# The tail of a graph layer on one core: result loads moved behind the node-sum gathers, two experts summed on TensorE, gates found in two halves

## The chip, the cores and the metric

The kernel runs on one core of one Trainium2 chip. The metric is device time in microseconds (us) of one execution; the time before is the median of three runs. A core has five engines that run side by side and wait for one another through semaphores: TensorE (PE, matmuls; PEld loads its weights), VectorE (DVE), ScalarE (ACT), GpSimd (POOL, here used for gathers and scatters by index) and SyncE (SP, which issues transfers). All transfers are carried by the core's 16 DMA engines.

## The reference, cut to what matters

The program normalises `x` (3125 rows of 256), adds a graph convolution and a token mixer, and ends with the layer that the change is in: graph attention over 32768 edges gives every row four gates, and the row's result is the sum of four experts weighted with them.

```python
def _forward(x, edge_index, W_gat, att_src, att_dst, b_gat, ln_gamma, ln_beta, W1, b1, W2, b2):
    h = (x_flat @ W_gat).reshape(M, HEADS, NUM_EXPERTS)          # 4 heads, 4 experts
    e = leaky_relu(a_src[src] + a_dst[dst])
    ee = exp(e - segment_max(e, dst)[dst])
    alpha = ee / (segment_sum(ee, dst)[dst] + 1e-16)
    agg = segment_sum(h[src] * alpha[:, :, None], dst) + b_gat
    scores = _layernorm(agg, ln_gamma, ln_beta).reshape(M, HEADS, NUM_EXPERTS).mean(1)
    topk_s, topk_i = top_k(scores, 2)
    w = softmax(topk_s)
    for ei in range(NUM_EXPERTS):
        g = where(topk_i == ei, w, 0.0).sum(-1)
        hh = gelu(x @ W1[ei] + b1[ei])
        out = out + g[..., None] * (hh @ W2[ei] + b2[ei])
x = x + out
```

## The kernel before, in words

The rows stand in T = 25 tiles of 128 nodes; `X[:, t, :]` is tile t. Tiles are taken in groups of four: groups 0 to 5 have four tiles, group 6 (`GROUPS`) has the last one. The order of work on each engine is written out by hand, one block of code per engine; a semaphore wait holds everything behind it on that engine.

*Experts.* TensorE runs `moe(g, tiles)` for the groups in turn: `first(g, e, tiles)` is x @ W1 of expert e (line 958), ScalarE applies the GELU (`gelus`, line 704), `second(g, e, tiles)` is the product with W2 (line 969), and VectorE adds the bias and takes the result out of PSUM (`emit`, line 1568). ScalarE may fill the hidden buffer of expert e only when `second` of expert e - 2 is done. The results of groups 0 to 4 (`KEPT`) go to a DRAM buffer, `y_dram`, because SBUF has no room for them; those of groups 5 and 6 stay in SBUF, in the region XN. Late, when regions RQ, RT and RR are free, SP loads them back with `load_y` (line 383): four transfers of 512 KB, one per expert, for each of five groups. Before the change SP issues groups 2, 3 and 4 as soon as the last expert result is out, then group 0, then group 1 once `corr_ready` is signalled.

*Attention.* The edges, sorted by destination, lie 256 to a partition, and VectorE scans them in seven pieces; the running sums go to a DRAM table, `sums2`. A node's sum is the row at its last edge, which GpSimd gathers (line 568, 25 gathers of 128 rows of 96 bytes into `nodes`). Where a node's edges cross from one partition to the next, a carry is needed: three TensorE products with ones (lines 986, 988) or weights (line 991), with VectorE and one ScalarE exponential (line 731) between them, end in `crow`, and `corr_ready`. GpSimd scatters `crow` into a zeroed DRAM table `corr` (line 567), and ScalarE then loads that table into `carried` (line 733): 3200 pieces of 96 bytes.

*Gates.* VectorE waits for `carried`, merges the self loops into it (`shares_of`, lines 1702 to 1719), waits for all 25 gathers (`nodes_in`), and finds the gates of all 25 tiles (lines 1723 to 1770): merge, division, layer norm, mean over heads, the rank of each expert, softmax over two. ScalarE helps with three exponentials and a square root. The signal is `gates_ready`.

*Combination.* In the order of groups `ORDER`, X gets the sum of gate times result. For the (tile, expert) pairs in `ON_PE` ScalarE makes a diagonal matrix of gates (line 748) and TensorE multiplies it with the result into PSUM (line 1010); the others are one multiply-add each on VectorE (line 1784). Then VectorE adds the PSUM banks to X (line 1789) and SP stores the group. Two sets of PSUM banks and of diagonals alternate: TensorE starts round i when VectorE has added round i - 2 (`gb_added`).

In the names that the profile prints, RR, RQ, RT, RS and XN are big SBUF regions that are reused: RR holds `nodes`, `carried`, `crow` and two loaded groups, RQ two, RT one. "bank" is a PSUM bank.

Of the kernel before, what the change touches and what calls it, by code (L numbers as in the profile page):

```python
# [7 lines left out]
AX = mybir.AxisListType  # L8
# [5 lines left out]
T = 25  # L14
# [20 lines left out]
ON_PE = ((0, 3), (0, 2), (1, 3), (2, 3), (2, 2), (3, 3))  # L35
# [12 lines left out]
ORDER = (5, 2, 3, 4, 0, 1, 6)  # L48
# [107 lines left out]
def build(nc, A, out):  # L156
    with ExitStack() as ctx:
# [114 lines left out]
        diag = [cut(RS, 6 * P * b, 6, P) for b in range(2)]  # L272
# [31 lines left out]
        def results(g, e):  # L304

            if g < KEPT:
# [25 lines left out]
         nodes_in, gate_go, gate_done, ep_done, ehid_out, eo_done, eo_out, gates_ready, diag_ready, gb_done, gb_added, combined, out_done) = (  # L332
# [9 lines left out]
                "nodes_in gate_go gate_done ep_done ehid_out eo_done eo_out gates_ready diag_ready gb_done gb_added combined out_done").split())  # L342
# [4 lines left out]
        recs_back = [sem(f"recs_back{i}") for i in range(2)]  # L347
        slot = [sem(f"slot{i}") for i in range(16)]
# [41 lines left out]
        def _(sp):  # L390
# [74 lines left out]
            for g in (2, 3, 4):  # L465
                load_y(sp, g)
# [16 lines left out]
        def _(gp):  # L483
# [88 lines left out]
        def _(act):  # L572
# [161 lines left out]
            for merge in range(2):  # L734
                act.wait_ge(node_go, merge + 1)
                act.activation(nexp, nexp, ACT.Exp).then_inc(node_done, 1)

            root(6, gstat[:, :, 1], gstat[:, :, 1])
            act.wait_ge(gate_go, 1)
            act.activation(rank[:, :, :], gates[:, :, :], ACT.Exp).then_inc(gate_done, 1)  # L740

            act.wait_ge(gates_ready, 1)
            for i, g in enumerate(ORDER):
                if i >= 2:
                    act.wait_ge(gb_done, i - 1)
                for n, (j, e) in enumerate(ON_PE):
                    if 4 * g + j < T:
                        act.activation(diag[i % 2][:, n, :], ident[:, :], ACT.Copy,
                                       scale=gates[:, 4 * g + j, e:e + 1]).then_inc(diag_ready, 1)


        @block.tensor
        def _(pe):
# [243 lines left out]
            for i, g in enumerate(ORDER):  # L997
# [7 lines left out]
                for n, j, e in some:  # L1005
# [3 lines left out]
                    alone = j % 2 == 1  # L1009
                    last = mm(o, diag[i % 2][:, n, :], results(g, e)[:, j, :], start=(e == 3), stop=(alone or e == 2))  # L1010
# [4 lines left out]
        def _(ve):  # L1015
# [662 lines left out]
            for e in range(NE):  # L1678
                emit(GROUPS, e)
# [3 lines left out]
            edge_rows(DG2, crow[:, 0:GH])  # L1683
            ve.wait_ge(carry_done, 3)
# [3 lines left out]
            ve.sem_inc(carry_go, 1)  # L1688
            ve.wait_ge(esc_done, len(PIECES) + 1)
            tt(weight, weight, M2.unsqueeze(1).to_broadcast([P, GH, P]), ALU.mult).then_inc(carry_go, 1)  # L1690
            ve.wait_ge(carry_done, 4)
# [5 lines left out]
            most = nodes3[:, :, 0:GH]  # L1697
            mine, other = nexp[:, :, 0:GH], nexp[:, :, GH:2 * GH]
            over_experts = lambda times: times.unsqueeze(3).to_broadcast([P, T, GH, NE])

            def shares_of(k, a, b):
                v(tt(most, a, b, ALU.max))
                v.go(tt(mine, a, most, ALU.subtract))
                v(tt(other, b, most, ALU.subtract))
                ve.sem_inc(node_go, 1)
                ve.wait_ge(node_done, k)

            def shrink(part, times):
                v.go(tt(part[:, :, GH:2 * GH], part[:, :, GH:2 * GH], times, ALU.mult))
                v.go(tt(by_head(part[:, :, 2 * GH:ROW2]), by_head(part[:, :, 2 * GH:ROW2]), over_experts(times), ALU.mult))  # L1710

            ve.wait_ge(corr_in, 16)
            shares_of(1, carried[:, :, 0:GH], loop)
            shrink(carried, mine)
            v.go(tt(by_head(nodes2), by_head(HT[:, :, 2 * GH:ROW2]), over_experts(other), ALU.mult))
            v.join()
            v.go(tt(carried[:, :, GH:2 * GH], carried[:, :, GH:2 * GH], other, ALU.add))
            v.go(tt(carried[:, :, 2 * GH:ROW2], carried[:, :, 2 * GH:ROW2], nodes2, ALU.add))
            v(cp(carried[:, :, 0:GH], most))

            ve.wait_ge(nodes_in, 16 * T)
            by_node = lambda row: row.unsqueeze(2).to_broadcast([P, T, GH])
            v(tt(nodes[:, :, 0:GH], nodes[:, :, 0:GH], by_node(reached), ALU.mult))
            v(tt(nodes[:, :, 0:GH], nodes[:, :, 0:GH], by_node(unreached), ALU.add))
            shares_of(2, nodes[:, :, 0:GH], carried[:, :, 0:GH])
            shrink(nodes, mine)
# [83 lines left out]
```

## Time and profile before

| | |
|---|---|
| median of 3 runs | 1680.53 us (1679.24 to 1683.08) |
| the profiled execution | 1680.78 us, span 1678.9 us |
| busy share of the span | PE 74%, PEld 46%, DVE 68%, ACT 29%, POOL 67% |
| instructions | 19164 |
| mean granted TensorE clock | 0.888 of full speed |
| moved by DMA | 109.84 MB, 65 GB/s over the span |

Times in the rows count from the span's start. "Idle before <- releaser" is how long the engine stood still ahead of a row's first instruction, and what ended that. The whole change lies behind 1562 us, where the last scans of the edges end; what comes ahead of that is the same program.

### The profile page before, as it was taken

Reading aid. Unit: us, or ns where it says so; the run is one execution under the profiler, and the core shown is the slowest. Engines: PE = TensorE matmul, PEld = TensorE weight load, DVE = VectorE, ACT = ScalarE, POOL = GpSimd, SP = SyncE. Lnnn points to the kernel's source line nnn. Section 1 sums busy time; section 2 is a strip of 40 time slices with the busy share of each in tenths; the row PEclk is TensorE's granted clock in tenths of the full one; section 3 lists DMA queues with packets and bytes.
Section 4 is the critical chain, followed back from the end, with each engine's and each line's share of the span. In section 5 each row is a group of like instructions: output and inputs, shape, how many; then the busy total and the mean of one; then the engine's idle time right before and its main releaser. Section 6 shows DMA issues by size and latency. Waiting matters only on the chain. (4 is left out here: it accounts for less than half of the span.)

```text
span 1678.9 us, 19164 instructions
## 1 busy us (share of the span) xinstructions
PE 1246.3 (74%) x4652; PEld 776.3 (46%) x4652; DVE 1148.9 (68%) x3562; ACT 486.8 (29%) x958; POOL 1121.7 (67%) x1166
## 2 busy tenths in 40 slices
PE   0007884699999788777677878884699999999505
PEld 0005741255556444444334444563656676666404
DVE  7985446788899689999789999857611323234347
ACT  0003521222221444444434444324321222222212
POOL 2777777777777677777777777750577777777500
PEclk9999965799999779999879999857599999999757
DMA  5001210000000233333333333373012121221542
GB/s 159 8 2 27 64 50 2 2 2 3 3 2 2 79 104 104 104 106 104 105 103 103 105 105 105 106 76 107 12 36 61 47 62 48 62 62 34 153 122 77
DMA packets 98457, 109.84 MB, mean 65 GB/s; under 512 B 41634, under 2 KB 81724, under 8 KB 98364
## 3 DMA queue, kind: packets, MB, share of 16 engines
q0 software_dynamic: 43520, 62.08, 15.8%
q1 hardware_dynamic: 41708, 42.01, 7.7%
q10 hardware_dynamic: 13136, 4.69, 1.1%
q8 instruction: 37, 0.61, 0.2%
q14 instruction: 56, 0.46, 0.1%
HBM read 85.66 MB, written 23.03 MB: 65 GB/s over the span
## 5 line engine op out<-in xcount | busy, mean ns | idle before, releaser
L545 POOL DMA_INDIRECT RT<-table,POSI x440 | 423.5, 962 | 139.5 <-PE bank L904 80.1
L533 POOL DMA_INDIRECT recs<-RS,POSI x392 | 390.1, 995 | 156.0 <-issue 123.7
L904 PE MATMUL bank<-RT 128*128 128x256 f32 x880 | 326.0, 460 | 105.7 <-ACT RT L664 50.8
L664 ACT ACTIVATE RT<-RR,RS 128x128 f32<-128x128 f16 x440 | 229.5, 525 | 328.4 <-PE bank L904 325.1
L559 POOL DMA_INDIRECT RR<-table,SRCSI x256 | 247.5, 967 | 81.3 <-issue 81.3
L904 PEld LDWEIGHTS bank<-RT 128*128 128x128 f32 x880 | 157.7, 213 | 239.3 <-ACT RT L664 146.5
L1321 DVE TENSOR_SCALAR RR<-iota,K,VAL 128x256 f16<-128x256 f16 x516 | 185.9, 360 | 9.4 <-PE bank L866 8.2
L1322 DVE TENSOR_SCALAR RR<-iota,K,KI 128x256 f16<-128x256 f16 x516 | 188.7, 366 | 0.0
L958 PE MATMUL bank<-XN,RQ 128*128 128x512 f32 (+1 forms) x448 | 181.0, 558 | 5.6 <-ACT RT L704 5.2
L969 PE MATMUL bank<-RQ,RT 128*128 128x256 f32 x800 | 176.1, 379 | 0.0
L969 PEld LDWEIGHTS bank<-RQ,RT 128*128 128x128 f32 x800 | 151.8, 190 | 28.2 <-issue 8.6
L958 PEld LDWEIGHTS bank<-XN,RQ 128*128 128x128 f32 x448 | 82.5, 196 | 93.5 <-issue 81.6
L866 PE MATMUL bank<-RR 128*128 128x512 f16 x344 | 121.5, 396 | 5.5 <-DVE RR L1322 4.0
L704 ACT ACTIVATE RT<-bank,eb 128x512 f32<-128x512 f32 (+1 forms) x112 | 71.1, 641 | 186.9 <-PE bank L958 186.6
L1437 DVE TENSOR_TENSOR XN<-XN,bank 128x256 f32 x220 | 90.3, 410 | 27.4 <-PE bank L904 21.5
L1568 DVE TENSOR_TENSOR ring_n<-bank,rowv 128x512 f32<-128x512 f32 x20 | 13.8, 691 | 124.1 <-PE bank L969 124.1
L876 PE MATMUL bank<-RT,RR 128*128 128x512 f32 (+1 forms) x224 | 97.5, 562 | 1.0 <-ACT RT L642 0.9
L1321 DVE TENSOR_SCALAR RT<-iota,K,VAL 128x256 f16<-128x256 f16 x252 | 91.2, 362 | 3.6 <-PE bank L866 2.8
L1322 DVE TENSOR_SCALAR RT<-iota,K,KI 128x256 f16<-128x256 f16 x252 | 93.0, 369 | 0.0
L885 PE MATMUL bank<-RT,RR 128*128 128x256 f32 x400 | 90.6, 380 | 0.6 <-ACT RR L649 0.5
L649 ACT ACTIVATE RR<-bank,fb 128x512 f32<-128x512 f32 (+1 forms) x56 | 35.9, 641 | 187.5 <-PE bank L876 187.2
L885 PEld LDWEIGHTS bank<-RT,RR 128*128 128x128 f32 x400 | 75.5, 190 | 12.0 <-ACT RR L649 1.0
(384 smaller groups left out, 1660.0 us busy)
## 6 DMA issues: line engine op xcount, KB each, us to landing
RT<-table,POSI POOLq DMA_INDIRECT x440, 2.8
recs<-RS,POSI POOLq DMA_INDIRECT x392, 2.1
y_dram<-ring_n SPq DMA_DIRECT2D x20, 256.0 KB, 2.2
y_dram<-ring_t SPq DMA_DIRECT2D x20, 256.0 KB, 2.2
RQ<-in_L_ffn_W SPq DMA_DIRECT2D x2, 2048.0 KB, 11.9
RR<-table,SRCSI POOLq DMA_INDIRECT x256, 2.3
RQ<-y_dram SPq DMA_DIRECT2D x8, 512.0 KB, 7.7
RR<-y_dram SPq DMA_DIRECT2D x8, 512.0 KB, 12.6
```

What stands on the lines that cost most here:

```text
L533: gp.indirect_dma_start(recs, at_index(POSI, c), REC[:, c, :], None).then_inc(scattered[h], 16)
L545: gp.indirect_dma_start(ROWS[j % 16], None, table1, at_index(POSI, j)).then_inc(slot[j % 16], 16)
L559: gp.indirect_dma_start(G[:, c, :], None, table2, at_index(SRCSI, c)).then_inc(rows2_in[h], 16)
L664: act.activation(SW[j % 8], of_chunk[j // BUNCH % 2][:, :, j % BUNCH], ACT.Copy, scale=REC[:, j:j + 1, 2]).then_inc(sw_ready, 1)
L866: mm(B[6][:, :], by_place, rhs[c % RING], start=(c == 0), stop=(c == C2 - 1), skip_group_check=True).then_inc(perm_used, 1)
L876: last = mm(B[2 + m % 2][:, 0:n], W1s[:, k, P * m:P * m + P], H2T[b][:, k, 0:n], start=(k == 0), stop=(k == KT - 1))
L885: last = mm(B[4 + j % 2][:, 0:D], HID[b][:, k, P * j:P * j + P], W2s[:, k, :], start=(k == 0), stop=(k == FM - 1))
L904: mm(B[j // 2 % 4][:, 0:D], SW[j % 8], ROWS[j % 16], start=(j % 2 == 0), stop=(j % 2 == 1)).then_inc(seg_done, 1)
L958: last = mm(B[2 + m % 2][:, 0:n], EW1[:, e, k, P * m:P * m + P], X2T[:, k, g * 512:g * 512 + n], start=(k == 0), stop=(k == KT - 1))
L969: last = mm(B[4 + b][:, D * j:D * j + D], EHID[e % 2][:, k, P * (2 * h + j):P * (2 * h + j) + P], EW2[:, e, k, :], start=(k == 0), stop=(k ...
L1321: ts(rhs[c % RING][:, 0:C2], iota[:, 0:C2], K1[:, c:c + 1], DST_OFF[:, c:c + 1], ALU.is_equal, ALU.mult)
L1322: ts(rhs[c % RING][:, C2:2 * C2], iota[:, 0:C2], K1[:, c:c + 1], SRC_OFF[:, c:c + 1], ALU.is_equal, ALU.mult).then_inc(perm_ready, 1)
```

## The change

Five things are edited:

- *Result loads.* SP waits for both halves of the node-sum gathers ahead of the first `load_y`, and takes the groups in the order 4, 3, 2, 0, 1.
- *Carries.* The last tile's expert products are written out instead of `moe(GROUPS, 1)`: the first carry product stands after two `first`, the second after one more `second` and `first`, the third ahead of the last `second`. VectorE's four `emit` are spread among the carry steps.
- *Gates in two halves.* `HALVES` is tiles 12 to 24, then tiles 0 to 11. GpSimd gathers in that order and places the scatter of `crow` behind nine gathers instead of 16. `find_gates(half)` does for 13 or 12 tiles what was done for 25; one copy is left out, and the comparisons of one expert no longer wait for each other. ScalarE makes the diagonals of the first two groups between the halves.
- *Two experts on TensorE.* `ON_PE` holds experts 3 and 2 of all four tiles of a group: eight products a group instead of six, and eight multiply-adds on VectorE instead of ten. `ORDER` becomes 5, 4, 3, 2, 0, 1, 6.
- *Combination.* It is split into `by_gates` (the multiply-adds) and `from_pe` (the PSUM banks). The first group's `by_gates` comes between the halves, its `from_pe` behind the second.

```diff
-ON_PE = ((0, 3), (0, 2), (1, 3), (2, 3), (2, 2), (3, 3))
+ON_PE = tuple((j, e) for j in range(4) for e in (3, 2))
-ORDER = (5, 2, 3, 4, 0, 1, 6)
+ORDER = (5, 4, 3, 2, 0, 1, 6)
+HALVES = ((12, T), (0, 12))
...
-        diag = [cut(RS, 6 * P * b, 6, P) for b in range(2)]
+        diag = [cut(RS, 8 * P * b, 8, P) for b in range(2)]
...
             sp.wait_ge(eo_out, 2 + 8 * GROUPS + NE)
-            for g in (2, 3, 4):
+            for half, (low_t, high_t) in enumerate(HALVES):
+                sp.wait_ge(nodes_in[half], 16 * (high_t - low_t))
+            for g in (4, 3, 2):
                 load_y(sp, g)
             sp.wait_ge(sums_out, 16 * len(PIECES))
             load_y(sp, 0)
...
-            for t in range(T):
-                if t == 16:
-                    gp.wait_ge(corr_ready, 1)
-                    gp.indirect_dma_start(corr, at_index(corri, 0), crow, None).then_inc(corr_out, 16)
-                gp.indirect_dma_start(nodes[:, t, :], None, sums2, at_index(endi, t)).then_inc(nodes_in, 16)
+            for half, (low_t, high_t) in enumerate(HALVES):
+                for t in range(low_t, high_t):
+                    if t == HALVES[0][0] + 9:
+                        gp.wait_ge(corr_ready, 1)
+                        gp.indirect_dma_start(corr, at_index(corri, 0), crow, None).then_inc(corr_out, 16)
+                    gp.indirect_dma_start(nodes[:, t, :], None, sums2, at_index(endi, t)).then_inc(nodes_in[half], 16)
...
+            for half, (low_t, high_t) in enumerate(HALVES):
+                some = slice(low_t, high_t)
+                act.wait_ge(node_go, 2 + half)
+                act.activation(nexp[:, some, :], nexp[:, some, :], ACT.Exp).then_inc(node_done, 1)
+                root(6 + half, gstat[:, some, 1], gstat[:, some, 1])
+                act.wait_ge(gate_go, half + 1)
+                act.activation(rank[:, some, :], gates[:, some, :], ACT.Exp).then_inc(gate_done, 1)
+                act.wait_ge(gates_ready, half + 1)
+                for i in range(2) if half == 0 else range(2, GROUPS + 1):
+                    diagonal(i)
...
-            moe(GROUPS, 1)
+            first(GROUPS, 0, 1)
+            first(GROUPS, 1, 1)
             pe.wait_ge(carry_go, 2)
             mm(B[6][:, :], ones[:, :], DG.rearrange("p a b -> p (a b)"), start=True, stop=True).then_inc(carry_done, 1)
+            second(GROUPS, 0, 1)
+            first(GROUPS, 2, 1)
             pe.wait_ge(carry_go, 3)
             mm(B[7][:, :], ones[:, :], DG2.rearrange("p a b -> p (a b)"), start=True, stop=True).then_inc(carry_done, 1)
+            second(GROUPS, 1, 1)
+            first(GROUPS, 3, 1)
+            second(GROUPS, 2, 1)
             pe.wait_ge(carry_go, 5)
             for h in range(GH):
                 last = mm(B[1][:, 5 * h:5 * h + 5], weight[:, h, :], small[:, 32 + 5 * h:37 + 5 * h], start=True, stop=True)
             last.then_inc(carry_done, 1)
+            second(GROUPS, 3, 1)
...
+            def find_gates(half):
+                low_t, high_t = HALVES[half]
+                some, tiles = slice(low_t, high_t), high_t - low_t
+                ve.wait_ge(nodes_in[half], 16 * tiles)
...
-                    v(tt(nodes3[:, :, 0:e], gates[:, :, 0:e], me.to_broadcast([P, T, e]), ALU.is_ge))
+                        v.go(tt(shares3[:, :, 0:e], weights_of[:, :, 0:e], me.to_broadcast([P, tiles, e]), ALU.is_ge))
...
+            find_gates(0)
+            by_gates(0)
+            find_gates(1)
+            from_pe(0)
+            for i in range(1, GROUPS + 1):
+                by_gates(i)
+                from_pe(i)
```

How the instructions move is shown at three places. The first is TensorE at the last tile's experts, before; 958 and 969 are `first` and `second`, 986, 988 and 991 the carry products:

```order
L958 MATMUL bank<-XN,RQ 128x128 x16
L969 MATMUL bank<-RQ,RT 128x256 x4
L958 MATMUL bank<-XN,RQ 128x128 x8
L969 MATMUL bank<-RQ,RT 128x256 x4
L958 MATMUL bank<-XN,RQ 128x128 x8
L969 MATMUL bank<-RQ,RT 128x256 x8
L986 MATMUL bank<-RS,ones 128x512
L988 MATMUL bank<-RS,ones 128x512
L991 MATMUL bank<-small,RT 128x5 x4
```

and with the change, where 969 and 980 are `first` and `second`, and 998, 1002 and 1008 the carry products:

```order
L969 MATMUL bank<-XN,RQ 128x128 x16
L998 MATMUL bank<-RS,ones 128x512
L980 MATMUL bank<-RQ,RT 128x256 x4
L969 MATMUL bank<-XN,RQ 128x128 x8
L1002 MATMUL bank<-RS,ones 128x512
L980 MATMUL bank<-RQ,RT 128x256 x4
L969 MATMUL bank<-XN,RQ 128x128 x8
L980 MATMUL bank<-RQ,RT 128x256 x4
L1008 MATMUL bank<-small,RT 128x5 x4
L980 MATMUL bank<-RQ,RT 128x256 x4
```

The first carry product moved ahead of three pairs of expert products, and only one expert product is left behind the last of them.

The second place is SP from the last store of sums on, before, with the semaphores that each issue waits for:

```order
L460 DMA sums<-RR 128x384 [waits sums_ready]
L383 DMA RQ<-y_dram 128x4x256 [waits y_out3,y_out2,eo_out,y_out1,y_out0]
L383 DMA RQ<-y_dram 128x4x256 x7
L383 DMA RT<-y_dram 128x4x256 x4
L383 DMA RR<-y_dram 128x4x256 [waits sums_out]
L383 DMA RR<-y_dram 128x4x256 x3
L383 DMA RR<-y_dram 128x4x256 [waits corr_ready]
```

and with the change:

```order
L462 DMA sums<-RR 128x384 [waits sums_ready]
L385 DMA RT<-y_dram 128x4x256 [waits eo_out,y_out3,nodes_in0,y_out2,nodes_in1,y_out1,y_out0]
L385 DMA RT<-y_dram 128x4x256 x3
L385 DMA RQ<-y_dram 128x4x256 x8
L385 DMA RR<-y_dram 128x4x256 [waits sums_out]
L385 DMA RR<-y_dram 128x4x256 x3
L385 DMA RR<-y_dram 128x4x256 [waits corr_ready]
```

All twenty loads now stand behind both halves of the gathers, and RT (group 4) comes first.

The third place is VectorE where the first half's gates end, with the change (1797 ends `find_gates`, 1811 is `by_gates`, 1750 begins the second half):

```order
L1797 TENSOR_TENSOR gates<-gates,small 128x52 [waits vec_step]
L1811 SCALAR_TENSOR_TENSOR X<-XN,gates,X 128x256 [waits vec_step,eo_out]
L1811 SCALAR_TENSOR_TENSOR X<-XN,gates,X 128x256 x3
L1811 SCALAR_TENSOR_TENSOR X<-XN,gates,X 128x256 [waits vec_step]
L1811 SCALAR_TENSOR_TENSOR X<-XN,gates,X 128x256 x3
L1750 TENSOR_TENSOR RR<-RR,cnts 128x12x4 [waits vec_step,nodes_in1]
L1751 TENSOR_TENSOR RR<-RR,cnts 128x12x4 [waits vec_step]
```

The eight multiply-adds of group 5 stand between the halves; before, all combination stood behind the gates of all tiles.

## Rows read from the trace of the kernel before

**Rows 1.** Timeline, 1562 to 1586 us: start us, us, engine, line [idle before <-releaser].
```profile
1562.40 0.87 DVE L1670 TENSOR_SCALAR RS<-ident,small 128x128 f32<-128x128 f32 x4
...
1564.15 1.89 PE L969 MATMUL bank<-RQ,RT 128*128 128x256 f32 x8
...
1568.00 1.89 PE L969 MATMUL bank<-RQ,RT 128*128 128x256 f32 x8
...
1572.43 1.28 ACT L731 ACT_TABLE_LOAD   x1
...
1575.30 1.02 PE L986 MATMUL bank<-RS,ones 128*128 128x512 f32 x2
...
1578.80 1.12 PE L988 MATMUL bank<-RS,ones 128*128 128x512 f32 x2 [2.48 <-DVEq L1672]
...
1582.59 1.87 PE L991 MATMUL bank<-small,RT 128*128 128x5 f32 x8 [2.66 <-DVE RT L1690]
...
1585.08 1.00 POOL L567 DMA_INDIRECT corr<-RR,corri  x1 [1.10 <-DVEq L1694]
```

**Rows 2.** Windows of all engines, 1580 to 1600 us: PE, PEld, DVE, ACT, POOL busy.
```profile
1580.00:1600.00 20.00, 1.87 (x8) 1.78 (x8) 2.03 (x7) 0.63 (x1) 12.58 (x14) 0.52 1.10 310
```

**Rows 3.** DMA issues of the whole span: count, KB each, median us to landing.
```profile
table<-RS SPq DMA_DIRECT2D x5, 60.0 KB, 2.0
...
RR<-corr ACTq DMA_DIRECT2D x1, 300.0 KB, 21.9
...
corr<-RR,corri POOLq DMA_INDIRECT x1, 5.7
```

**Rows 4.** Timeline of VectorE, 1612 to 1675 us, columns as in rows 1.
```profile
1612.75 0.26 DVE L1702 TENSOR_TENSOR RR<-RR,rank 128x100 f32<-128x100 f32 x1 [28.01 <-DMA RR<-corr]
...
1616.15 0.26 DVE L1723 TENSOR_TENSOR RR<-RR,cnts 128x100 f32<-128x100 f32 x1
...
1621.46 0.57 DVE L1735 TENSOR_TENSOR RR<-RR,small 128x400 f32<-128x400 f32 x1
...
1635.55 4.30 DVE L1784 SCALAR_TENSOR_TENSOR X<-XN,gates,X 128x256 f32<-128x256 f32 x10 [0.16 <-DVE gates L1770]
...
1641.63 1.28 DVE L1789 TENSOR_TENSOR X<-X,bank 128x512 f32<-128x512 f32 x2 [1.79 <-PE bank L1010]
...
1649.07 4.30 DVE L1784 SCALAR_TENSOR_TENSOR X<-RQ,gates,X 128x256 f32<-128x256 f32 x10 [0.24 <-DVE X L1789]
...
1654.99 4.30 DVE L1784 SCALAR_TENSOR_TENSOR X<-RT,gates,X 128x256 f32<-128x256 f32 x10 [0.24 <-DVE X L1789]
...
1673.96 0.42 DVE L1789 TENSOR_TENSOR X<-X,bank 128x256 f32<-128x256 f32 x1 [0.21 <-DVE X L1784]
```

**Rows 5.** The gathers of line 568; then issues and queue of 1562 to 1577 us.
```profile
L568 POOL DMA_INDIRECT RR<-sums,endi x25: 940/944/961, 1564.3 to 1596.4; - x25
...
q0 software_dynamic: 288, 0.11, 5.8%
...
RR<-sums,endi POOLq DMA_INDIRECT x11, 2.3
```

**Rows 6.** DMA queue of ScalarE's issues, 1600 to 1603 us: packets, MB, share of 16 engines.
```profile
q10 hardware_dynamic: 513, 0.05, 14.2%
```

**Rows 7.** Issues of line 383: ns min/median/max, first and last start; us to landing min/median/max.
```profile
L383 SPq DMA_DIRECT2D RR<-y_dram x8: 1425/2568/3066, 1589.8 to 1606.9; - x8
L383 SPq DMA_DIRECT2D RT<-y_dram x4: 1496/1598/1757, 1583.2 to 1588.0; - x4
...
DMA to landing us min/median/max: 3.9/9.6/15.9
```

**Rows 8.** Timeline of TensorE in the combination: first and fourth round.
```profile
1636.03 5.46 PE L1010 MATMUL bank<-XN,RS 128*128 128x256 f32 x12 [51.57 <-ACT RS L748]
...
1648.95 2.86 PE L1010 MATMUL bank<-RT,RS 128*128 128x256 f32 x12 [1.88 <-DVEq L1791]
```

**Rows 9.** Windows as in rows 2, in the first round; the granted clock is third from the end.
```profile
1636.00:1639.00 3.00, 2.97 (x7) 2.46 (x8) 2.93 (x9) 3.00 (x11) 0.00 (x0) 0.50 0.00 0
```

More of the change, by code:

```diff
@@ L347, in build @@
         recs_back = [sem(f"recs_back{i}") for i in range(2)]
+        nodes_in = [sem(f"nodes_in{h}") for h in range(2)]
         slot = [sem(f"slot{i}") for i in range(16)]
@@ L733, in _, with diagonal @@
             act.dma_start(carried, corr[0:NP, :].rearrange("(t p) f -> p t f", p=P)).then_inc(corr_in, 16)
[L734 to L743, printed above, removed]
+            act.wait_ge(node_go, 1)
+            act.activation(nexp, nexp, ACT.Exp).then_inc(node_done, 1)
+            def diagonal(i):
+                g = ORDER[i]
                 if i >= 2:
@@ L1008, in _ @@
                     o = B[2 + 2 * (i % 2) + j // 2][:, D * (j % 2):D * (j % 2) + D]
-                    alone = j % 2 == 1
-                    last = mm(o, diag[i % 2][:, n, :], results(g, e)[:, j, :], start=(e == 3), stop=(alone or e == 2))
+                    last = mm(o, diag[i % 2][:, n, :], results(g, e)[:, j, :], start=(e == 3), stop=(e == 2))
                 last.then_inc(gb_done, 1)
@@ L1683, in _ @@
             edge_rows(DG2, crow[:, 0:GH])
+            emit(GROUPS, 0)
             ve.wait_ge(carry_done, 3)
@@ L1688, in _ @@
             ve.sem_inc(carry_go, 1)
+            emit(GROUPS, 1)
             ve.wait_ge(esc_done, len(PIECES) + 1)
             tt(weight, weight, M2.unsqueeze(1).to_broadcast([P, GH, P]), ALU.mult).then_inc(carry_go, 1)
+            emit(GROUPS, 2)
             ve.wait_ge(carry_done, 4)
@@ L1694, in _, with shares_of @@
             ve.sem_inc(corr_ready, 1)
[L1697 to L1701, printed above, removed]
+            emit(GROUPS, 3)
+            def shares_of(k, some, a, b):
+                most = nodes3[:, some, 0:GH]
                 v(tt(most, a, b, ALU.max))
-                v.go(tt(mine, a, most, ALU.subtract))
-                v(tt(other, b, most, ALU.subtract))
+                v.go(tt(nexp[:, some, 0:GH], a, most, ALU.subtract))
+                v(tt(nexp[:, some, GH:2 * GH], b, most, ALU.subtract))
@@ L1705, in shares_of, with shrink @@
                 ve.sem_inc(node_go, 1)
                 ve.wait_ge(node_done, k)
-            def shrink(part, times):
+            def shrink(part, times, tiles):
                 v.go(tt(part[:, :, GH:2 * GH], part[:, :, GH:2 * GH], times, ALU.mult))
-                v.go(tt(by_head(part[:, :, 2 * GH:ROW2]), by_head(part[:, :, 2 * GH:ROW2]), over_experts(times), ALU.mult))
+                v.go(tt(by_head(part[:, :, 2 * GH:ROW2]), by_head(part[:, :, 2 * GH:ROW2]),
+                        times.unsqueeze(3).to_broadcast([P, tiles, GH, NE]), ALU.mult))
@@ L1712, in _ @@
             ve.wait_ge(corr_in, 16)
[L1713 to L1715 removed]
+            every = slice(0, T)
+            shares_of(1, every, carried[:, :, 0:GH], loop)
+            shrink(carried, nexp[:, :, 0:GH], T)
+            v.go(tt(by_head(nodes2), by_head(HT[:, :, 2 * GH:ROW2]),
+                    nexp[:, :, GH:2 * GH].unsqueeze(3).to_broadcast([P, T, GH, NE]), ALU.mult))
@@ L1716, in _ @@
             v.join()
-            v.go(tt(carried[:, :, GH:2 * GH], carried[:, :, GH:2 * GH], other, ALU.add))
+            v.go(tt(carried[:, :, GH:2 * GH], carried[:, :, GH:2 * GH], nexp[:, :, GH:2 * GH], ALU.add))
             v.go(tt(carried[:, :, 2 * GH:ROW2], carried[:, :, 2 * GH:ROW2], nodes2, ALU.add))
[L1719 to L1723, printed above, removed]
@@ L1776, in _, with by_gates @@
+            def by_gates(i):
+                g = ORDER[i]
                 if g < KEPT:
```

106 lines of the change are left out of this document (56 added, 50 removed).

## The prediction

> **What bounds the kernel now.** Everything edited lies behind the last scan of the edges, so the shares of the whole span decide nothing. I read the timeline of the tail first, for what each engine waited for, then a window of the longest wait, then the DMA issues with their times to landing. Three stretches follow each other.
>
> *Carries.* The diagonal for the first carry product is written at 1562.40, but TensorE reaches that product only at 1575.30, behind the last tile's experts; the third starts at 1582.59 and `crow` is scattered at 1585.08 [rows 1].
>
> *A transfer.* VectorE then does nothing for 28.01 us and starts the merge at 1612.75, released by the load of `corr` [rows 4]. The scatter takes 5.7 us to land and the load behind it 21.9 us [rows 3]: 1585.1 + 5.7 + 21.9 = 1612.7, the whole wait. Meanwhile VectorE is busy 2.03 of 20 us, while the DMA share is 1.10 and 310 GB/s move [rows 2]: the result loads, issued from 1576.0 on [rows 7]. So that stretch is bound by DMA, and by loads that nobody needs yet.
>
> *VectorE.* From 1612.75 on it is a VectorE chain: merge 3.4 us, gates of 25 tiles 19.4 us (1616.15 to 1635.55), then the combination. A full round takes 5.92 us (1649.07 to 1654.99), 4.30 of them for ten multiply-adds; only the first round waits for TensorE, 1.79 us. The last addition ends at 1674.38, and the store behind it ends the span 4.5 us later [rows 4].
>
> The profiled execution took 1680.78 us, 1.9 more than its span and 0.25 above the median of the runs. The sum is made against it. A measurement of this kernel can tell about 0.2% (3.4 us) from no change.
>
> **The change, part by part.** *Carries earlier.* TensorE now does the first carry product (1.02 us) where the first `second` stood, so that one goes from 1564.15 to 1565.2. One `second` and the `first` behind it take 3.85 us (1564.15 to 1568.00); then come the second carry product (1.12 us) at 1569.05 and the next `second` at 1570.2. VectorE has its operand ready before that: between the first two products in the old order lay 3.5 us, and here 4.9. ScalarE's last GELU and the table change (1572.43) came 4.4 us behind that `second`, so now at 1574.6; the table is loaded at 1575.9. The exponential and the mask behind it are what is left of the 3.8 us from the second to the third product without the product (1.1) and VectorE's four operations (1.3): 1.4 us, so the third product starts at 1577.3 and the scatter, 2.5 us behind it as before, at 1579.8 [rows 1]. Gain 5.3 us. Ends: 0, if all still waits for the experts, and 9, since GpSimd is busy with its first nine gathers until 1575.8 (one per 1.28 us: 25 steps from 1564.3 to 1596.4 [rows 5]). The spread `emit` cost nothing extra: they are the same four, in gaps where VectorE waits for TensorE.
>
> *Loads later: the scatter.* With no result load before the gathers have landed, the scatter lands as the gathers did before the loads began, in 2.3 us [rows 5] instead of 5.7 [rows 3]: gain 3.4, at worst 0.
>
> *The load of `corr`.* The trace never shows it alone. It is 3200 pieces of 96 bytes. From below: the five stores of the attention table are 640 such pieces each and land in 2.0 us [rows 3], so not under 2.0. From above, without result loads: if each piece costs what a gather's does when alone (5.8% of 16 engines over 15 us for 288, 48 ns [rows 5]), 3200 x 48 / 16 = 9.6 us and 2.3 us to land, 11.9. The nearest row is this load's own queue: 513 packets in 3 us took 14.2% of 16 engines, 13.3 ns each [rows 6], so 3200 x 13.3 / 16 = 2.7 us, with the 2.3 us of a landing 5.0; I take 5.1. Gain 21.9 - 5.1 = 16.8, by the upper end 10. The Trainium skill ("DMA: Bandwidth & Descriptors", Anatomy of one DMA) fits a transfer as about 2.0 us plus its bytes at 436 GB/s, which for 300 KB would be 2.7 us (an estimate from that page) and the sum 2.4 us lower. That fit knows only bytes; the table stores [rows 3], at 60 KB in 2.0 us, neither contradict nor confirm it for 3200 small pieces.
>
> So VectorE starts the merge at 1579.8 + 2.3 + 5.1 = 1587.2 instead of 1612.75: **-25.5 us**. The first half's gathers do not hold it: the scatter takes one place, four gathers follow until 1584.9, landed at 1587.2, and they are needed only behind the merge, at 1590.6.
>
> *Gates in two halves.* An operation on 100 elements takes 0.26 us and one on 400 takes 0.57 [rows 4]: 1 ns an element and 0.155 us fixed. The 50 operations (counted in the order), each with an assumed gap of 0.04 us to the next, make 9.75 us fixed, and 19.4 - 9.75 = 9.65 go by elements. A half has 49 operations, 9.55 us fixed, less about 0.5 for comparisons that no longer wait for each other, and 13/25 or 12/25 of the elements: 14.0 and 13.6 us, together 27.6. **+8.2 us**, since both halves are on VectorE, which is the bound. With a gap of 0.10 the fixed part would be 12.75 and the two halves cost 2.9 more. Ends: 0, and +19.4 if each half costs what the whole did.
>
> *Where the second half could wait.* First half's gates at 1590.6 + 14.0 = 1604.6, then eight multiply-adds of 0.43 us: VectorE asks for the second half at 1608.1. GpSimd's last gather starts at 1581.1 + 15 x 1.28 = 1600.3 and lands at 1602.6: hidden by 5.5 us. ScalarE makes sixteen diagonals in between; 12 of them with their products took 5.46 us [rows 8], so at most 7.3, and VectorE needs ScalarE's exponential some 4.9 us behind the first gates: 0, at worst 2.4.
>
> *Two experts on TensorE.* Two multiply-adds fewer in each of six groups: 12 x 0.43 = **-5.2 us**. TensorE has 8 products a round instead of 6. At the later rounds' pace (2.86 for 6 [rows 8]) that is 3.8 us, inside VectorE's new round of 5.92 - 0.86 = 5.06. The first round's products run beside the second half's gates, so the wait of 1.79 goes too: **-1.8 us**.
>
> *Result loads.* They start when the last gather has landed, 1602.6. In the steady state one is issued per 1.6 us (those into RT [rows 7]), so twenty take 32 us, and with 2.3 us for a landing the last group is there at 1637. By the terms above VectorE asks for the first loaded group at 1623.1 (arrival 1611.3) and for the last at 1643.4: hidden by 6 us at the least. Without that cover each late us would be one on the end. The stores of finished groups stand behind the loads on SP; by 1635 all loads are issued, and the last two stores are not touched.
>
> Sum: -25.5 + 8.2 - 5.2 - 1.8 = -24.3; 1680.8 - 24.3 = **1656.5 us**.
>
> **The rivals.** *The load of `corr` is slow in itself (small pieces).* Then it takes 11.9 us, and all moves by 6.8: 1663.3. For it: 48 ns a piece in the gathers [rows 5]; against it: 13.3 ns in the load's own queue [rows 6].
>
> *TensorE becomes the bound.* In the first round its granted clock was 0.50 [rows 9], the 1.2 GHz level, after 51.57 us of idling, and 6 products took 5.46 us [rows 8]. If it stays there, a round takes 7.3 us; the four rounds from 1623.1 on end at 1652.3, and with the additions and the last tile (3.3) VectorE ends at 1655.6 instead of 1650.1: 1662. Against it: in the fourth round the products ran at twice the pace.
>
> *The late loads become the bound.* This is the one that can end above the time before. If a load takes p us, VectorE has the last group at 1602.6 + 2.3 + 20p, and from there one round, the last tile, the store and what lies around the span take 13.4. With 1.6 it is hidden. With the 2.57 and 3.07 us of the RR loads' issues [rows 7] the end is 1669.7 and 1679.7. From p = 3.12 on the change loses; if loads did not overlap at all, at the least landing time of 3.9 [rows 7], it is 1696. The Trainium skill ("DMA: Bandwidth & Descriptors", Rules for kernel authors) advises to issue a transfer early and wait for it late, and the change delays twenty of them by 26 us. For the rival speaks that its slow issues are the loads into RR, which are the last here too; against it, that these ran beside the load of `corr` and the gathers, which are over by then, and that RT's ran at 1.6.
>
> *The change doesn't do what it says.* If the 21.9 us were the load's own and not the result loads', 16.8 us of the gain are gone: 1673.3. Against it: the gathers, no larger than before, also land later once the loads run (2.3 us at the median of 1562 to 1577 [rows 5], 5.7 for the scatter [rows 3]).
>
> **How the numbers follow.** Forecast 0.64 (1651 to 1661 by the spread of carries and gates), slow `corr` load 0.12, TensorE 0.10, late loads 0.10 (0.03 of it faster, 0.02 same, 0.05 slower), no relief 0.04. Faster: 0.64 + 0.12 + 0.10 + 0.04 + 0.03 = 0.93. The range, 1650 to 1667, takes in the first three cases up to 1663 and their errors together; it leaves out late loads (0.10), no relief (0.04) and some 0.06 at the edges.
>
> **What the next profile would show.** Right: the scatter of `crow` near 1580; the load of `corr` landing in about 5 us and no result load issued before 1602; VectorE's idle time before the merge down from 28 to some 6 us; two gate stretches of about 14 us; rounds of 5.1 us with no wait for TensorE or a load; DMA above 300 GB/s only behind 1602. Wrong: a long wait of VectorE for the `corr` load with nothing beside it, waits of VectorE for RT, RQ or RR to be loaded, or for a bank.

## The result, and the profile after

The changed kernel takes 1654.72 us (median of four runs, 1652.61 to 1658.19), the kernel before, run beside it, 1679.9 us: a ratio of 0.9842, 95% interval 0.9823 to 0.9861. It is faster by 25 us, 1.6%.

The profiled execution is the slowest of the four, 1658.19 us. Its page gives the span, and busy time, share and instructions of each engine:

```profile
span 1656.4 us, 19276 instructions
...
PE 1256.0 (76%) x4676; PEld 787.4 (48%) x4676; DVE 1150.9 (69%) x3598; ACT 493.5 (30%) x975; POOL 1120.6 (68%) x1166
```

What comes ahead of the changed part is the same program, and it is done 2.1 us later in this execution than in the one of before. To compare tails I therefore count from one row that both have, VectorE's copy of the last sums behind the last scan. In the timeline of before it is

```profile
1562.19 0.17 DVE L1674 COPY small<-RR 128x4 f32<-128x4 f32 x1
```

and 116.7 us follow it to the end of the span (1678.9). After the change the timeline of all engines (start us, us, engine, line, and in brackets the idle time before) begins with the same copy, and 92.1 us follow it: **24.6 us less**.

```profile
1564.31 0.17 DVE L1691 COPY small<-RR 128x4 f32<-128x4 f32 x1
...
1567.15 1.46 PE L998 MATMUL bank<-RS,ones 128*128 128x512 f32 x2
...
1577.58 1.28 ACT L736 ACT_TABLE_LOAD   x1
...
1580.28 1.05 PE L1008 MATMUL bank<-small,RT 128*128 128x5 f32 x8 [1.39 <-DVE RT L1707]
...
1581.95 1.00 POOL L572 DMA_INDIRECT corr<-RR,corri  x1 [4.61 <-DVEq L1712]
...
1584.13 0.38 ACTq L738 DMA_DIRECT2D RR<-corr  x1
...
1588.82 0.26 DVE L1719 TENSOR_TENSOR RR<-RR,rank 128x100 f32<-128x100 f32 x1 [3.85 <-DMA RR<-corr]
...
1592.22 0.21 DVE L1750 TENSOR_TENSOR RR<-RR,cnts 128x52 f32<-128x52 f32 x1
...
1605.08 2.03 SPq L385 DMA_DIRECT2D RT<-y_dram  x4
...
1606.13 3.38 DVE L1811 SCALAR_TENSOR_TENSOR X<-XN,gates,X 128x256 f32<-128x256 f32 x8 [0.16 <-DVE gates L1797]
...
1606.61 6.54 PE L1027 MATMUL bank<-XN,RS 128*128 128x256 f32 x16 [22.09 <-ACT RS L748]
...
1609.72 0.21 DVE L1750 TENSOR_TENSOR RR<-RR,cnts 128x48 f32<-128x48 f32 x1 [0.21 <-DVE X L1811]
...
1613.46 3.72 PE L1027 MATMUL bank<-RT,RS 128*128 128x256 f32 x16 [0.31 <-DMA RT<-y_dram]
...
1623.14 1.28 DVE L1820 TENSOR_TENSOR X<-X,bank 128x512 f32<-128x512 f32 x2
...
1624.67 3.38 DVE L1811 SCALAR_TENSOR_TENSOR X<-RT,gates,X 128x256 f32<-128x256 f32 x8 [0.24 <-DVE X L1820]
...
1629.78 3.38 DVE L1811 SCALAR_TENSOR_TENSOR X<-RQ,gates,X 128x256 f32<-128x256 f32 x8 [0.24 <-DVE X L1820]
...
1645.13 3.38 DVE L1811 SCALAR_TENSOR_TENSOR X<-RR,gates,X 128x256 f32<-128x256 f32 x8 [0.24 <-DVE X L1820]
...
1651.47 0.42 DVE L1820 TENSOR_TENSOR X<-X,bank 128x256 f32<-128x256 f32 x1 [0.21 <-DVE X L1811]
```

Read VectorE's rows in order. The merge (L1719) starts 24.51 us behind the copy; before it was 50.56 [rows 4]. The wait ahead of it has shrunk from 28.01 us to 3.85, still for the load of `corr`. The two gate stretches run from 1592.22 to 1606.13 and from 1609.72 to 1623.14. Behind them the rounds (1624.67, 1629.78) have no wait but their own 0.2 us.

The windows of all engines show what moved (busy time of PE, PEld, DVE, ACT and POOL, the granted clock, DMA share, GB/s):

```profile
1580.00:1600.00 20.00, 4.23 (x16) 3.07 (x16) 10.40 (x37) 3.13 (x5) 13.82 (x14) 0.63 0.32 24
1600.00:1620.00 20.00, 10.26 (x32) 7.88 (x32) 16.90 (x71) 8.58 (x22) 2.84 (x3) 0.67 0.76 235
1620.00:1640.00 20.00, 13.41 (x49) 10.78 (x50) 17.52 (x46) 10.61 (x35) 0.00 (x0) 0.76 1.09 353
```

Before the change 310 GB/s moved from 1580 to 1600 us and VectorE was busy 2.03 us [rows 2]; now 24 GB/s move and it is busy 10.40. The loads' traffic lies behind 1605, under the gates and the combination. In the DMA view of 1582 to 1590 us the load of `corr` is alone with a few gathers:

```profile
q0 software_dynamic: 138, 0.06, 32.5%
q10 hardware_dynamic: 3216, 0.31, 31.0%
...
RR<-corr ACTq DMA_DIRECT2D x1, 300.0 KB, 4.7
...
corr<-RR,corri POOLq DMA_INDIRECT x1, 2.2
```

It landed in 4.7 us where it had taken 21.9, the scatter in 2.2 where it had taken 5.7 [rows 3].

### The profile page after: what moved, and what is told of

Its sections match the earlier page's. It is cut to its first block, busy times and chain, and to the rows that moved or that the text cites. A ratio compares the mean times of both kernels' runs of the same rounds, so it can differ in the third digit from the quotient of the medians.

```text
span 1656.4 us, 19276 instructions
## 1 busy us (share of the span) xinstructions
PE 1256.0 (76%) x4676; PEld 787.4 (48%) x4676; DVE 1150.9 (69%) x3598; ACT 493.5 (30%) x975; POOL 1120.6 (68%) x1166
## 3 DMA queue, kind: packets, MB, share of 16 engines
q0 software_dynamic: 43520, 62.08, 16.8%
## 4 chain that ended last, share of the span: by engine, by line
PE 57%; DVE 21%; DMA 8%; issue 5%; ACT 5%; POOL 3%; DVEq 1%; ACTq 0%; POOLq 0%
PE bank L915 11%; PE bank L969 10%; PE bank L980 10%; DMA RT<-table,POSI 7%; PE bank L887 5%; PE bank L877 5%; PE bank L896 4%; ACT RT L669 3%; POOL RT L549 2%; PE bank L855 2%; PE bank L819 2%; PE bank L817 1%; DVE RR L1339 1%; DVE RR L1075 1%; DVE RR L1338 1%
## 5 line engine op out<-in xcount | busy, mean ns | idle before, releaser
L915 PEld LDWEIGHTS bank<-RT 128*128 128x128 f32 x880 | 162.4, 217 | 232.7 <-ACT RT L669 147.7
L1338 DVE TENSOR_SCALAR RR<-iota,K,VAL 128x256 f16<-128x256 f16 x516 | 184.5, 358 | 10.3 <-PE bank L877 8.1
L1454 DVE TENSOR_TENSOR XN<-XN,bank 128x256 f32 x220 | 90.5, 411 | 27.2 <-PE bank L915 21.8
```

What stands on the lines that cost most here:

```text
L915: mm(B[j // 2 % 4][:, 0:D], SW[j % 8], ROWS[j % 16], start=(j % 2 == 0), stop=(j % 2 == 1)).then_inc(seg_done, 1)
L1338: ts(rhs[c % RING][:, 0:C2], iota[:, 0:C2], K1[:, c:c + 1], DST_OFF[:, c:c + 1], ALU.is_equal, ALU.mult)
```

## The experiments

The kernel before was run beside each on the same chip; its median lay between 1678.88 and 1681.59 us. So medians of different submissions compare to 2 or 3 us at best. For single effects I use the **tail**: from the copy above to the end of the span, in the profiled execution (116.7 before; 92.1 and, in a second execution below, 90.5 with the change). It leaves out the part upstream, but two tails of one kernel still differ by 1.6 us.

TensorE's rows show where most of these 1.6 us come from. Ahead of the first carry product it does 24 products of the last tile's experts, here in the kernel before, in the change, and in the second execution of the change:

```profile
1559.72 4.59 PE L958 MATMUL bank<-XN,RQ 128*128 128x128 f32 x24 [2.78 <-ACT RT L704]
...
1561.83 5.52 PE L969 MATMUL bank<-XN,RQ 128*128 128x128 f32 x24 [2.71 <-ACT RT L709]
...
1559.50 4.71 PE L969 MATMUL bank<-XN,RQ 128*128 128x128 f32 x24 [3.87 <-ACT RT L709]
```

The mean granted clock in these stretches is 0.63, 0.50 and 0.66. With the lower level, 0.50, through the whole stretch the scatter of `crow` is issued 17.64 us behind the copy and the merge starts at 24.51; in the second execution it is 16.46 and 22.89: 1.2 us by the scatter, and 0.4 more by the load of `corr`, which took 4.7 us and 4.2. What decides the clock is not shown: five of the twelve profiles have 0.50 throughout (the change, its loads early, its loads still later, late carries with early loads, the second one of nine products), the other seven 0.63 to 0.66. So tails are best compared within these two groups, and where a pair is mixed I give the second execution of the change beside the first. By that measure the change itself takes 26.2 us off the tail (116.7 to 90.5), not 24.6.

### Only the loads moved, in the kernel before

```diff
             sp.wait_ge(eo_out, 2 + 8 * GROUPS + NE)
+            sp.wait_ge(nodes_in, 16 * T)
             for g in (2, 3, 4):
```

> The kernel before with one line more: SP waits for all 25 gathers ahead of the result loads; nothing else is changed. Theory: the load of corr lands in about 5 us, the merge ends near 1596, the gates start when the last gather has landed, near 1599 instead of 1616, and the kernel takes 17 us less than before, 1663. Rival (late loads become the bound): VectorE waits for loaded groups in the combination and more than half of that is given back, 1670 or more.

Measured: 1664.85 us (1664.47 to 1668.97), ratio 0.992 (0.9907 to 0.9933); tail 100.9, 15.8 less. VectorE's waits:

```profile
DVE RR L1703 <- DMA RR<-corr: 6.8, 1, 6.8
DVE RR L1724 <- DMA RR<-sums,endi: 5.7, 1, 5.7
```

One semaphore wait brings more than half of the gain: with nothing ahead of it the load of `corr` lands in 4.3 us, and the merge starts 29.35 us behind the copy instead of 50.56, 21.2 earlier. But the gates gain only 15.5 of that, since now the 25 gathers arrive last, 5.7 us behind the merge. The loads issued from 1600 on stop nobody, which speaks against the late loads as a bound.

### The change without its loads' wait

```diff
             sp.wait_ge(eo_out, 2 + 8 * GROUPS + NE)
-            for half, (low_t, high_t) in enumerate(HALVES):
-                sp.wait_ge(nodes_in[half], 16 * (high_t - low_t))
             for g in (4, 3, 2):
```

> The changed kernel with SP's wait for the gathers taken out again, so that the twenty result loads start when the last expert result is out, about 1585 us, one microsecond behind the issue of the load of corr. Theory (the result loads make that load and the gathers slow): the load of corr lands in 10 to 20 us instead of 4.7, the second half's gathers land late as well, and the time rises by 6 to 15 us over the changed kernel. Rival (the load's time is its own, the result loads only happen to run beside it): it still lands in about 5 us and the time stays within 2 us.

Measured: 1663.41 us, but 1656.06 to 1668.47 over six runs; ratio 0.9896 (0.9873 to 0.992); tail 95.8, 3.7 longer. The load of `corr` took 6.7 us, not the 10 to 20 that I expected. The profiled timeline shows why:

```profile
1584.36 0.38 ACTq L736 DMA_DIRECT2D RR<-corr  x1
...
1585.30 3.02 SPq L385 DMA_DIRECT2D RT<-y_dram  x4
...
1591.06 0.26 DVE L1717 TENSOR_TENSOR RR<-RR,rank 128x100 f32<-128x100 f32 x1 [5.86 <-DMA RR<-corr]
...
1596.09 0.21 DVE L1748 TENSOR_TENSOR RR<-RR,cnts 128x52 f32<-128x52 f32 x1 [1.61 <-DMA RR<-sums,endi]
```

The carries are earlier in this kernel, so the load of `corr` was issued 0.9 us ahead of the first result load. It hardly suffered; the gathers behind it did (5.8 us to land at the median of all 25). So this run does not test what loads ahead of `corr` do. By the medians it is 8.7 us slower than the change, inside the 6 to 15 expected, but its runs lie near 1656 and from 1662 to 1668, and the one profile, of 1662.04 us, cannot say what the others did.

### The same two orders of loads, with late carries

To put the loads ahead of `corr` again, the last tile's experts and the carries go back to their old order on TensorE and VectorE, with SP's wait (first) and without it (second).

```diff
-            first(GROUPS, 0, 1)
-            first(GROUPS, 1, 1)
+            moe(GROUPS, 1)
             pe.wait_ge(carry_go, 2)
...
-            second(GROUPS, 0, 1)
-            first(GROUPS, 2, 1)
             pe.wait_ge(carry_go, 3)
...
```

> The changed kernel with the last tile's experts and the carry products in the order of before. Theory (the end hangs on when crow is scattered): the scatter comes 5 us later after the last scan, the load of corr still lands in under 6 us, and all behind it moves by the same 5 us: 5 us slower than the changed kernel, 1660. Rival (the second half's gathers or the result loads end the chain anyway): within 2 us.

> The kernel of the run before it, without SP's wait for the gathers: the result loads then fill the queues some 12 us ahead of the load of corr, as in the kernel before the change. Theory (what queues ahead sets the time of that load; in the run with early loads and early carries it had a head start of about a microsecond): the load of corr takes 15 us or more instead of under 6, and the time is 10 to 17 us above the run before it. Rival (the load's time is its own): the same time as the run before it within 2 us.

Measured with the wait: 1663.52 us (1662.84 to 1665.16), ratio 0.9897 (0.9884 to 0.991); tail 97.5. The scatter is issued 22.98 us behind the copy instead of 17.64: 5.34 us later, and the tail is 5.4 longer. But this execution has the higher clock ahead of the carries; against the second execution of the change the scatter is 6.5 us later (16.46) and the tail 6.9 longer. By the medians it is 8.8 slower, where 5 was expected; against that second execution (1654.25 us) 2.4 us of the difference lie ahead of the copy. So like for like the earlier carries are worth more than the 5.3 that the prediction had for them, some 6.5 to 7 us.

Measured without it: 1680.22 us (1676.67 to 1682.63), ratio 0.999 (0.9981 to 0.9999); tail 115.8. The two kernels differ in SP's wait alone, and in 16.7 us by the medians, 18.3 by the tails (1.2 of them the lower clock ahead of its carries, by which the scatter comes at 24.14 instead of 22.98). Two experts on TensorE and the halves are in both, and without the wait next to nothing of their gain is left. VectorE's wait:

```profile
DVE RR L1708 <- DMA RR<-corr: 24.4, 1, 24.4
```

and the DMA view of 1594 to 1613 us, in which the load of `corr` lies (queue: packets, MB, share of 16 engines; then the issues):

```profile
q1 hardware_dynamic: 5343, 5.31, 96.5%
q10 hardware_dynamic: 3216, 0.31, 14.3%
...
RR<-corr ACTq DMA_DIRECT2D x1, 300.0 KB, 18.3
```

A packet of `corr` takes 14.3% of 16 x 19 us / 3216 = 13.5 ns here, and 31.0% of 16 x 8 us / 3216 = 12.3 ns alone. The pieces themselves are hardly slower; what has grown is the time between them. In the same stretch 5343 packets of result loads passed, 1.66 for each piece of `corr`, at 96.5% of 16 x 19 us / 5343 = 55 ns each. The rival "the 21.9 us are the load's own" falls with this pair.

### The gates in one piece

```diff
-HALVES = ((12, T), (0, 12))
+HALVES = ((0, T),)
...
-                for i in range(2) if half == 0 else range(2, GROUPS + 1):
+                for i in range(GROUPS + 1):
...
-            find_gates(1)
```

> The changed kernel with one half that holds all 25 tiles. Theory (the halves pay because the first one fills the time until the last gather has landed, and the second one covers TensorE's first round at the low clock): the gates start near 1605 instead of 1592, take 19 us in place of 27.3, and the first round waits some 3 to 4 us for TensorE; 6 to 8 us slower than the changed kernel. Rival (the halves only cost fixed time on VectorE, which is the bound): 8 us faster.

Measured: 1661.51 us (1660.75 to 1665.02), ratio 0.9899 (0.9884 to 0.9913); tail 98.2, 6.1 longer (7.7 against the second execution of the change, whose clock ahead of the carries it shares). VectorE's rows:

```profile
1583.21 0.26 DVE L1719 TENSOR_TENSOR RR<-RR,rank 128x100 f32<-128x100 f32 x1 [3.02 <-DMA RR<-corr]
...
1600.65 0.26 DVE L1750 TENSOR_TENSOR RR<-RR,cnts 128x100 f32<-128x100 f32 x1 [14.05 <-DMA RR<-sums,endi]
...
1618.97 3.38 DVE L1811 SCALAR_TENSOR_TENSOR X<-XN,gates,X 128x256 f32<-128x256 f32 x8 [0.16 <-DVE gates L1797]
...
1625.36 1.28 DVE L1820 TENSOR_TENSOR X<-X,bank 128x512 f32<-128x512 f32 x2 [3.01 <-PE bank L1027]
```

The gates alone are cheaper in one piece, 18.3 us instead of 27.3, but VectorE stands 14.05 us for the last gathers ahead of them. They end 58.60 us behind this execution's copy (1560.37), and with halves 58.83, or 57.22 in the second execution. What the halves add is that the first group's multiply-adds are already done by then (3.59 us, 1606.13 to 1609.72) and that the first round does not wait for TensorE (3.01 us here): 6.6, less the 0.2 that the gates end later than here, where 6.1 was measured; or, like for like, 6.6 and the 1.4 that they end earlier, where 7.7 was measured.

### Six products instead of eight

```diff
-ON_PE = tuple((j, e) for j in range(4) for e in (3, 2))
+ON_PE = ((0, 3), (0, 2), (1, 3), (2, 3), (2, 2), (3, 3))
...
```

The part left out ends the sum of a tile with a single product.

> The changed kernel with the six (tile, expert) pairs of before on TensorE. Theory (the combination is bound by VectorE): rounds of 5.9 us instead of 5.1, 4 to 5 us slower than the changed kernel. Rival (TensorE or the loads set the pace of the rounds): within 1.5 us.

Measured: 1658.79 us (1657.54 to 1663.36), ratio 0.9881 (0.9866 to 0.9896); tail 95.3, 3.2 longer (4.8 against the second execution of the change, whose clock ahead of the carries it shares); the median is 4.1 above the change's. Rounds are 5.92 us, with no wait for TensorE in the first either. So the first round's wait goes with the halves, and the two products are worth some 4 to 5 us, where the prediction had 5.2.

### Loads still later

In the change, SP waits for the second half's scores too, which moves all twenty loads by 16.6 us against the copy.

```diff
                 sp.wait_ge(nodes_in[half], 16 * (high_t - low_t))
+            sp.wait_ge(gate_go, 2)
             for g in (4, 3, 2):
```

> The changed kernel with the result loads held back further, until VectorE has the second half's ranks, 16 us later than the last gather. Theory (the loads are hidden by about 6 us in the changed kernel): 16 - 6 = 10 us slower than the changed kernel, with VectorE waiting for loaded groups, 1665. Rival (each microsecond of later loading is already one on the end): 16 us slower, 1671. Rival (loads never matter): no slower.

Measured: 1667.78 us (1667.01 to 1670.47), ratio 0.9921 (0.9909 to 0.9933); tail 103.55, 11.45 longer. Of VectorE's waits

```profile
DVE X L1821 <- PE bank L1028: 6.7, 4, 3.5
DVE X L1812 <- DMA RT<-y_dram: 5.5, 1, 5.5
```

the second was expected, the first not: more than half of the loss shows as waits for PSUM banks. TensorE's rows and the granted clock in their windows (third from the end) say why:

```profile
1629.01 6.75 PE L1028 MATMUL bank<-RT,RS 128*128 128x256 f32 x16 [16.91 <-DMA RT<-y_dram]
...
1635.60 3.62 PE L1028 MATMUL bank<-RQ,RS 128*128 128x256 f32 x16
...
1641.11 5.38 PE L1028 MATMUL bank<-RQ,RS 128*128 128x256 f32 x16 [1.90 <-issue]
```

```profile
1629.01:1635.60 6.59, 6.59 (x17) 5.28 (x18) 3.33 (x8) 0.00 (x0) 0.00 (x0) 0.53 1.10 348
1635.60:1639.20 3.60, 3.60 (x17) 2.85 (x15) 3.03 (x7) 2.45 (x8) 0.00 (x0) 1.00 1.10 348
```

TensorE stood still for 16.91 us, and the eight products behind that ran near the lower of its two levels (0.53, 1.2 GHz), in 6.75 us instead of 3.62. The mechanism of the rival "late loads become the bound" is thus real, but it begins past the cover that the change leaves.

### More products, and the change once more

Nine products a group, and all four of the last tile; the ninth diagonal lies in a free buffer.

```diff
-ON_PE = tuple((j, e) for j in range(4) for e in (3, 2))
+def on_pe(g):
+    if g == T // 4:
+        return [(n, 0, e) for n, e in enumerate((3, 2, 1, 0))]
+    return [(n, j, e) for n, (j, e) in enumerate(((0, 3), (0, 2), (0, 1), (1, 3), (1, 2), (2, 3), (2, 2), (3, 3), (3, 2)))]
```

> The changed kernel with nine products a group on TensorE instead of eight, and all four of the last tile. Theory (VectorE still sets the pace): rounds of 4.7 instead of 5.1 us, one multiply-add less in the first round, and two less on the last tile: 3.5 us faster than the changed kernel, 1651. Rival (TensorE, at 4.2 us for nine products at the higher clock and 7.4 at the lower, becomes the bound): waits of VectorE for PSUM banks, no faster.

Measured: 1652.18 us (1651.1 to 1657.35), ratio 0.9836 (0.982 to 0.9851); tail 89.4. Four of the five full rounds behind the first take 4.72 us, one 5.08, none with a wait for a bank:

```profile
1619.23 2.99 DVE L1820 SCALAR_TENSOR_TENSOR X<-RT,gates,X 128x256 f32<-128x256 f32 x7 [0.24 <-DVE X L1829]
...
1623.95 2.98 DVE L1820 SCALAR_TENSOR_TENSOR X<-RQ,gates,X 128x256 f32<-128x256 f32 x7 [0.24 <-DVE X L1829]
```

As it was within the scatter of the change's runs, both ran once more, side by side on one chip:

> The changed kernel, unedited, beside the nine products on one chip. Theory: 24 to 25 us under the kernel before, as in the first comparison; the part ahead of the last scan differs by some microseconds from execution to execution, so the stretch from the last scan on is the steadier measure: 92 us. Rival (the 24.6 us less in that stretch are an accident of one profile): more than 95 us.

> Nine products a group and all four of the last tile, as in the run of that name, on the same chip as the unedited change. Theory: 89.5 us from the last scan on, and a median 2 to 4 us under the changed kernel. Rival (the first comparison's difference was the chip): within 1 us of it.

Measured: the change 1654.25 us (1651.99 to 1655.04), ratio 0.9841 (0.9821 to 0.986), tail 90.5; nine products 1652.4 us (1650.7 to 1653.47), ratio 0.9829 (0.981 to 0.9847), tail 91.0. The medians differ by 1.85 us in the expected direction, the tails by 0.5 in the other, and the intervals overlap. But these two profiles differ in the clock ahead of the carries. Within a group the four tails agree: 89.4 against 90.5 at 0.63 and 0.66, 91.0 against 92.1 at 0.50, 1.1 us less in both. So the tail is shorter by about 1.1 us, and not by the 3.5 of the theory. One of its terms fails, and one is missing. The missing one: ScalarE has eighteen diagonals ahead of the second half's exponential instead of sixteen, and VectorE waits for it longer, in the change and with nine products:

```profile
1611.18 0.21 DVE L1726 TENSOR_TENSOR RR<-RR 128x48 f32<-128x48 f32 x1 [0.41 <-ACT RR L754]
...
1605.73 0.21 DVE L1735 TENSOR_TENSOR RR<-RR 128x48 f32<-128x48 f32 x1 [1.25 <-ACT RR L763]
```

The one that fails: the last tile's two multiply-adds save nothing. In all four profiles the span ends 6.4 to 6.5 us behind group 1's last addition, as if its store of 512 KB ended the span and the last tile lay beside it (that reading is not tested). Six multiply-adds less (2.3 us), less the 0.84 of the exponential and the 0.36 of the one longer round, are the 1.1.

## Why the prediction was right

The forecast was 1656.5 us; 1654.72 was measured, inside the range, and the tail lost 24.6 us where the sum had 24.3. The mechanism is the one forecast; that the two numbers lie within 0.3 us is partly luck. In the second execution of the change, with a clock ahead of the carries like that of the kernel before, the tail lost 26.2, and the carries gave 6.4 of it (22.89 to 16.46). Step by step in the first, by the copy row where starts are compared:

| step | forecast | measured |
|---|---|---|
| scatter of `crow` earlier | 5.3 us | 5.25 (22.89 to 17.64 behind the copy) |
| scatter lands | 2.3 us, 3.4 less | 2.2, 3.5 less |
| load of `corr` | 5.1 us, 16.8 less | 4.7, 17.2 less |
| merge starts earlier | 25.5 us | 26.05 |
| gates | 27.6 us, +8.2 | 13.91 + 13.42 = 27.33, +7.9 |
| combination (products and first wait) | -7.0 us | -6.5 |

The last line: before, 38.83 us passed from the end of the gates to the last addition's end (1635.55 to 1674.38 [rows 4]); now 3.59 us between the halves and 28.75 behind them (1623.14 to 1651.89). -26.05 + 7.93 - 6.49 = -24.6.

*Carries.* The order of products is right, the size is not. With the executions aligned by the copy (2.12 us), the table load and the third carry product came 0.86 us later than worked out (1580.28 - 2.12 = 1578.16 against 1577.3). The order is not the reason: the 24 products ahead ran at 0.50, and the first carry product began at 1565.03 by the time of before, not 1564.15. In the second execution the third one starts 14.78 us behind the copy, 0.33 earlier than worked out. From that product's start to the scatter it was then 1.67 us, not 2.5, as its matmuls took 1.05 us and not 1.87: the granted clock in them was 1.00, and before the change, behind a pause of 2.66 us [rows 1], 0.50. The prediction carried the time at the lower level over. In the first execution the two errors cancel. The four `emit` in the gaps did not hold up the carries.

*The load of `corr`.* This was the term with the widest bounds, 2.0 to 11.9 us, and the row of its own queue decided rightly: alone it takes 12.3 ns a packet against 13.3 in the crowd [rows 6], and lands in 4.0 to 4.7 us across the kernels in which nothing runs ahead of it. The 48 ns of the slow rival belong to the gathers. The Trainium skill ("DMA: Bandwidth & Descriptors", Anatomy of one DMA) gives a fit for transfers issued by GpSimd, 2.0 us plus the bytes at 436 GB/s, which would be an estimated 2.7 us here; this load is issued by ScalarE, and its rows show 4.0 to 4.7. The fit has no term for the number of pieces.

*Gates.* The +8.2 is right as the length of VectorE's work and wrong as the price of halving: that price depends on what else is in place. Without the halves this kernel is 6.1 to 7.7 us longer, since VectorE would stand 14.05 us for the gathers. The prediction could add its terms only because each stood for its part of one whole chain.

*Late loads.* Hidden as said, by 6.3 us where 6 was forecast. The issues of the loads in SP's row (ns min/median/max, first and last start) and the landing times:

```profile
L385 SPq DMA_DIRECT2D RQ<-y_dram x8: 613/1416/1666, 1607.2 to 1616.5; - x8
L385 SPq DMA_DIRECT2D RR<-y_dram x8: 1416/1418/1668, 1618.3 to 1628.6; - x8
...
DMA to landing us min/median/max: 3.8/8.8/10.2
```

The last is issued at 1628.6, there by 1638.8 at the latest, and needed at 1645.13. A load costs 1.42 us in the steady state, better than the 1.6 assumed and far from the 3.12 at which the change would lose; but a load lands up to 10.2 us behind its issue, not 2.3, and the two errors cancel (34.3 us forecast from the first issue to the last landing, 33.7 at the most measured). Moving the loads by another 16.6 us lost 11.45. That lies near the 10.3 beyond 6.3 us of cover, but by chance: VectorE did not wait for the last group there. It waited 5.5 us for the first loaded group, which the change has by 1613.46 and needs at 1624.67 (16.6 - 11.2 = 5.4), and then for PSUM banks.

*TensorE.* Its first eight products took 6.54 us at a granted clock of 0.56, beside the second half's gates where no one waits; the next took 3.72 at 1.00. Behind a pause of 7.36 us it fell to 0.50 once more (1624.54 to 1628.50), and again VectorE did not wait. So the rival that TensorE becomes the bound did not come; in the kernel with the loads held back further, part of it did.

## What to carry to other kernels

A long transfer time on the critical path need not be the transfer's own: look at what was issued ahead of it, price it by its own packets in the trace, and hold back what nobody needs yet, with a wait that still leaves the held loads a few us of cover. The Trainium skill's rule to issue early and wait late ("DMA: Bandwidth & Descriptors", Rules for kernel authors) lost 16.7 us in the pair with late carries, where the early loads stood ahead of a critical 300 KB load. An edit that makes an engine's work longer can still pay if it fills a wait, and its worth can be read only with the waits that the other edits leave behind. Before a difference of 1 or 2 us between two profiles is read as the edit's, check that the part ahead of the edit ran at the same clock in both.

## What was not expected of the hardware

*Order of issue counts for more than overlap.* The same load of `corr` beside the same result loads took 6.7 us when issued 0.9 us ahead of them and 18.3 when issued 14.7 us behind the first of them; the early-loads kernel spread over 12 us in its runs, the other changed kernels over 6.3 at most. The Trainium skill (same page, Queues, rings and completion order) says that each DMA engine takes turns between its queues packet by packet. A packet of that page holds several descriptors (about 9 to 17 as a rule), while the profile counts 3216 packets for 3200 pieces; so the 1.66 load packets for each piece of `corr` show that both queues were served side by side, and can neither confirm nor refute that rule.

*The low clock comes back within a stage.* After 16.91 us without work TensorE ran at 0.53, and in a later round of the same kernel eight products took 5.38 us at 0.68, after a pause of only 1.90. In the change, pauses of 1.40 us between rounds left it at 1.00: its products from 1639.89 took 3.72 us. With the loads held back further, the late operand cost TensorE's slowdown on top of its own delay.
